# Leaf layers of a hard-routed tree network: the third tree's scatter in the leaves' block, the last additions in pieces, DRAM rows ordered by partition

## The chip, the cores and the metric

The kernel runs on one core of one Trainium2 chip. The metric is the time of one launch in device microseconds (us), from runs that are timed without a profile; beside them stands one execution that was profiled. Engine names are those of the profile: PE is the matrix engine (PEld its weight loads), DVE the vector engine, ACT the scalar engine, POOL the GpSimd engine, SP the engine that does little but issue DMAs. A name with a q (SPq, POOLq) is an engine's sequencer, which issues DMAs, waits and drains.

## The reference, cut to what matters

The model has eight layers on `x` of 2 x 1024 tokens with 128 features (attention, experts, attention, tree layers, attention, experts, attention, a binary linear layer). The change touches the tree layers alone, the fourth. There each token walks down a binary tree of depth 8 by the sign of a dot product at each node, and the leaf that it reaches holds its own small network of 16 hidden units:

```python
for _ in range(DEPTH):
    logit = jnp.einsum('bsd,bsd->bs', x, nw[node]) + nb[node]
    node = 2 * node + 1 + (logit > 0).astype(jnp.int32)
leaf = node - NN
h = act(jnp.einsum('bsd,bsdl->bsl', x, w1[leaf]) + b1[leaf])
return jnp.einsum('bsl,bsld->bsd', h, w2[leaf]) + b2[leaf]
```

This is done with three trees for `q`, `k` and `v` (relu) on the normed input, then attention with them, `y = xn + att`, then a fourth tree (gelu), and `y + tree(y)` is added to `x`.

## The kernel before, in words

`program` (L2272) runs the stages one after the other; the tree stage is L2312 to L2327. It calls `leaf_layers` (L1615) twice: first with T = 3 trees (names that begin with `f3q`), and after `single_attention` (L2067) with T = 1 (`f3f`). Then a block of its own (L2322) adds `xn` and `q` to `x` (L2325, L2327). `recycle` (L49) and a layer norm follow.

`leaf_layers` has two blocks. A block is a set of programs, one for each engine, that synchronise by semaphores; at its end each engine drains (on POOL this is the row "POOLq DRAIN") and all meet at a barrier before the next block.

**Routing block** (scope `t`, L1639 to L1826). SP loads the node weights and clears the table `slots` in DRAM with 4 T DMAs (L1683). For each tree PE makes all logits (L1695), DVE turns them into a leaf and into a place for every token (L1731 to L1812): tokens are ranked within tiles of 8 leaves, and `slot_of` (L1812, a cast of 128 x 16 numbers) is the row of `slots` that a token goes to. POOL waits for `routed` of a tree and for the clearing, then scatters that tree's rows with 16 indirect DMAs of 128 rows each (L1823; a row is 128 features and 8 numbers, 544 bytes), and at the end waits until all have landed (L1826).

**Leaves' block** (scope `l`, L1829 to L2064). The slots of all trees are worked off in groups of 4 x 128 rows: 12 groups a tree, 36 in `f3q`, 12 in `f3f`. For group k:

- SP waits for `out_full` (group k - 4 is through PE), loads the group's rows (L1877, `block_rows`, buffers q = k mod 4), then two of the four 128 x 257 weight tiles, whose index it reads from `tile_of` (L1866, L1868), and stores the results of group k - 4 (L1885).
- PE turns the rows (L1906, waits for `rows_in`), turns the mask (L1910, waits for DVE's copy L2000), then does hidden units and mask of group k - 1 (L1920, L1926) and the output of group k - 2 (L1935).
- ACT copies the turned rows (L1963), issues the other two weight tiles of group k + 1 (L1868), and applies the activation to group k - 1 (L1971).
- DVE casts the mask (L2000), copies it (L2005), multiplies (L2013, group k - 1) and copies the output (L2022, group k - 2).
- POOL, beside all this, gathers each tree's output biases `b2` into `outs[n]` (L2056, 16 indirect DMAs), waits until that tree's groups are stored (L2060), and gathers the tree's results back in the order of the tokens (L2062, 16 indirect DMAs). DVE, after its loop, waits for a tree's 32 gathers and adds 128 x 2048 numbers (L2049).

Rows are numbered in DRAM so that a group's row c of partition p lies at c * 128 + p; a group's load and store therefore move 512 pieces of 544 and 512 bytes:

```python
sp.dma_start(block_rows[:, q, :, :],
             slots[bass.ds(k * 4 * P, 4 * P), :].rearrange("(c p) n -> p c n", p=P)
             ).then_inc(rows_in[q], 16)
```

Of the kernel before, what the change touches and what calls it, by code (L numbers as in the profile page):

```python
# [7 lines left out]
ACT = mybir.ActivationFunctionType  # L8
# [4 lines left out]
P = 128  # L13
B, S, D = 2, 1024, 128
NT = B * S // P
TB = S // P
W = 512
NG = B * S // W
# [1593 lines left out]
                    add(NG - 1)  # L1612


def leaf_layers(nc, name, y_tok, yT, outs, w, act_fn, consts):  # L1615

# [6 lines left out]
    BLOCKS = NT + TILES  # L1625
    GROUPS = len(outs) * BLOCKS // 4
    ROW = D + SUB
    T = len(outs)
    I32 = mybir.dt.int32
    slots = nc.dram_tensor(f"{name}_slots", [T * BLOCKS * P, ROW], F32, kind="Internal").ap()  # L1630
    results = nc.dram_tensor(f"{name}_results", [T * BLOCKS * P, D], F32, kind="Internal").ap()
    with Scope(nc, name) as outer:
        rows = outer.sb("rows", [P, T, NT, ROW])
        slot_of = outer.sb("slot_of", [P, T, NT], I32)
# [4 lines left out]
        with Scope(nc, name + "t") as m:  # L1639
# [16 lines left out]
            place = m.sb("place", [P, NT, TILES])  # L1656
            spot = m.sb("spot", [P, 3, NT])
            by_sub = m.sb("by_sub", [P, NT, SUB])
            l_ps = m.ps("l_ps", [P, 4, W])
            rank_ps = m.ps("rank_ps", [P, 2, W])  # L1660
            count_ps = m.ps("count_ps", [P, 2, W])
            loaded = m.sem("loaded")
            cleared = m.sem("cleared")
# [8 lines left out]
            with nc.Block() as block:  # L1672
# [46 lines left out]
                def _(dve):  # L1719
# [7 lines left out]
                    for n in range(T):  # L1727
# [81 lines left out]
                        dve.drain()  # L1809
                        nc.vector.tensor_reduce(spot[:, 2, :], place[:], AX_X, ALU.add)  # L1810
                        dve.drain()
                        nc.vector.tensor_copy(slot_of[:, n, :], spot[:, 2, :]).then_inc(routed, 1)  # L1812

                @block.gpsimd
                def _(pool):
                    pool.wait_ge(rows_copied, T)
                    for n in range(T):

                        pool.wait_ge(routed, n + 1)

                        pool.wait_ge(cleared, 16 * 4 * T)
                        for t in range(NT):
                            nc.gpsimd.indirect_dma_start(slots,  # L1823
                                                         bass.IndirectOffsetOnAxis(slot_of[:, n, t:t + 1], 0),
                                                         rows[:, n, t, :], None).then_inc(moved, 16)
                    pool.wait_ge(moved, 16 * NT * T)  # L1826


        with Scope(nc, name + "l") as m:  # L1829
# [29 lines left out]
            out_copied = m.sem("out_copied")  # L1859
            stored = [m.sem(f"stored{r}") for r in range(R)]  # L1860
            gathered = [m.sem(f"gathered{n}") for n in range(T)]
            LOOPS = GROUPS // Q

            def load_weights(engine, k, q, which):
# [6 lines left out]
            with nc.Block() as block:  # L1871
                @block.sync
                def _(sp):
                    def load(k, q):

                        sp.wait_ge(out_full, k + 1)
                        sp.dma_start(block_rows[:, q, :, :],  # L1877
                                     slots[bass.ds(k * 4 * P, 4 * P), :].rearrange("(c p) n -> p c n", p=P)
                                     ).then_inc(rows_in[q], 16)

                        load_weights(sp, k, q, (0, 1))

                    def store(k, r):
                        sp.wait_ge(out_copied, k + 1 + R)
                        sp.dma_start(results[bass.ds(k * 4 * P, 4 * P), :].rearrange("(c p) n -> p c n", p=P),  # L1885
                                     result[:, r, :, :]).then_inc(stored[r], 16)

                    sp.dma_start(ident_bf[:], consts["ident_bf"]).then_inc(const_in, 16)
                    sp.dma_start(widen[:], consts["widen"]).then_inc(const_in, 16)
                    for q in range(Q):  # L1890
                        load(q, q)
                    with sp.Fori(1, LOOPS) as i:
                        for q in range(Q):
                            load(Q * i + q, q)
                            store(Q * i + q - Q, q % R)
                    for q in range(Q):
                        store(GROUPS - Q + q, q % R)

# [96 lines left out]
                @block.vector  # L1995
                def _(dve):
                    def dve_sub(k, i, q):

                        dve.wait_ge(rows_in[q], 16 * (i + 1))
                        nc.vector.tensor_copy(sub_ones[:, q % R, :, :],  # L2000
                                              block_rows[:, q, :, D:ROW]).then_inc(sub_ready, 1)

                    def dve_turned(k, q):
                        dve.wait_ge(sub_out, k + 1)
                        nc.vector.tensor_copy(sub_turned[:, q % R, :], s_ps[:, 0:P]).then_inc(sub_copied, 1)  # L2005

                    def dve_own(k, q):
                        r = q % R
                        dve.wait_ge(active_done, k + 1 + R)
                        dve.wait_ge(mask_full, k + 1)  # L2010

                        dve.wait_ge(out_full, k + 1 + Q - R)
                        nc.vector.tensor_tensor(own[:, r, :], active[:, r, :], m_ps[:, r, :],  # L2013
                                                ALU.mult).then_inc(own_done, 1)

                    def dve_out(k, times, q):
                        r = q % R
                        dve.wait_ge(out_full, k + 1 + Q)
                        if not (isinstance(times, int) and times == 0):

                            dve.wait_ge(stored[r], 16 * times)
                        nc.vector.tensor_copy(result[:, r, :, :].rearrange("p c n -> p (c n)"),  # L2022
                                              o_ps[:, r, :]).then_inc(out_copied, 1)

                    def body(i, first):
                        for q in range(Q):
                            k = Q * i + q
                            dve_sub(k, i, q)
                            dve_turned(k, q)
                            if not (first and q == 0):  # L2030
                                dve_own(k - 1, (q - 1) % Q)
                            if not (first and q < 2):
                                dve_out(k - 2, 2 * i + q // 2 - 1, (q - 2) % Q)

                    dve.sem_inc(active_done, R)
                    dve.sem_inc(own_done, R)
                    dve.sem_inc(out_full, Q)
                    dve.sem_inc(out_copied, R)
                    dve.sem_inc(y_copied, 1)
                    body(0, True)  # L2040
                    with dve.Fori(1, LOOPS) as i:
                        body(i, False)
                    dve_own(GROUPS - 1, Q - 1)
                    dve_out(GROUPS - 2, GROUPS // 2 - 1, Q - 2)
                    dve_out(GROUPS - 1, GROUPS // 2 - 1, Q - 1)

                    for n in range(T):
                        dve.wait_ge(gathered[n], 32 * NT)
                        nc.vector.tensor_tensor(outs[n][:], outs[n][:], rows[:, n, :, 0:D], ALU.add)  # L2049

                @block.gpsimd
                def _(pool):

                    for n in range(T):
                        for t in range(NT):
                            nc.gpsimd.indirect_dma_start(outs[n][:, t, :], None, w["b2"],  # L2056
                                                         bass.IndirectOffsetOnAxis(leaf_of[:, n, t:t + 1], 0)
                                                         ).then_inc(gathered[n], 16)
                        for r in range(R):
                            pool.wait_ge(stored[r], 16 * (BLOCKS // 4 // R) * (n + 1))  # L2060
                        for t in range(NT):
                            nc.gpsimd.indirect_dma_start(rows[:, n, t, 0:D], None, results[0:(n + 1) * BLOCKS * P, :],  # L2062
                                                         bass.IndirectOffsetOnAxis(slot_of[:, n, t:t + 1], 0)
                                                         ).then_inc(gathered[n], 16)  # L2064


def single_attention(nc, name, xn, yT, q_tok, k_tok, v_tok, consts):  # L2067
# [204 lines left out]
def program(nc, a, out, stages=range(8)):  # L2272
    Scope.SPENT = []
    with Scope(nc, "all") as m:
# [37 lines left out]
        if 3 in stages:  # L2312
# [3 lines left out]
            with Scope(nc, "s3") as t:  # L2316
# [1 line left out]
                trees = [{n: a[f"f3_{k}_{n}"] for n in ("nw", "nb", "w12", "b2")} for k in ("qkv", "f")]  # L2318
                leaf_layers(nc, "f3q", xn, xT_h, (q, k, v), trees[0], ACT.Relu, consts)
                single_attention(nc, "a3", xn, xT_h, q, k, v, consts)  # L2320
                leaf_layers(nc, "f3f", xn, xT_h, (q,), trees[1], ACT.Gelu, consts)
                with nc.Block() as block:  # L2322
                    @block.vector
                    def _(dve):
                        nc.vector.tensor_tensor(x[:], x[:], xn[:], ALU.add)  # L2325
                        dve.drain()
                        nc.vector.tensor_tensor(x[:], x[:], q[:], ALU.add)  # L2327
        if 4 in stages:
            recycle(nc)
            wide_attention(nc, "a4", x, xT_h, [a[k] for k in ("a4_wq", "a4_wk", "a4_wv", "a4_wo", "a4_bo")],  # L2330
# [82 lines left out]
```

## Time and profile before

| what | value |
|---|---|
| timed runs | 3778.16 us median of 3 (3769.72 to 3779.87) |
| profiled execution, its own time | 3767.45 us |
| its span, first to last instruction | 3765.4 us |
| busy in the span: PE, DVE, ACT, POOL | 84%, 64%, 47%, 9% |
| `f3q` routing block, 1193.8 to 1318.6 us | 124.8 us; DVE 82.21, POOL 49.73 busy |
| `f3q` leaves' block, 1318.6 to 1523.3 us | 204.7 us; PE 129.62, POOL 92.15 busy |
| `f3f` routing block, 1607.8 to 1670.5 us | 62.7 us; DVE 28.75, POOL 15.43 busy |
| `f3f` leaves' block and additions, 1670.5 to 1764.9 us | 94.4 us; PE 43.70, POOL 30.31 busy |

How to read it: the first rows are the whole program, the last four the stretches that the change touches, 486.6 us in all. The layers lie one behind the other with barriers between, so what a stretch loses or gains moves everything behind it. A row of the timeline gives start, duration, engine, line, operation, what is written and read, and in brackets how long the engine sat idle before and what ended that.

### The profile page before, as it was taken

To read this page: it belongs to the slowest core of one execution; us is meant where nothing else is said; L and a number is where in the kernel's file an instruction comes from. 1 tells how busy PE (TensorE), PEld (TensorE's weight loads), DVE (VectorE), ACT (ScalarE), POOL (GpSimd) and SP (SyncE) were. 2 spreads that over 40 slices of the span, in tenths; PEclk is the share of its full clock that TensorE was granted. 3 is DMA by queue.
4 is the path that set the end of the run, shared out by engine and by line. 5 is a ranking of instruction groups with operands and counts; after the bars stand their busy time and mean duration, and the time that the engine had idled before them with its cause. 6 is when DMAs were issued, how large, how long until landed. Compare 5 with 4: busy or idle time off the path is not lost. (4 is left out here: it accounts for less than half of the span.)

```text
span 3765.4 us, 58759 instructions
## 1 busy us (share of the span) xinstructions
PE 3169.7 (84%) x21542; PEld 1463.5 (39%) x21546; DVE 2394.5 (64%) x4132; ACT 1770.7 (47%) x3303; POOL 328.1 (9%) x503
## 2 busy tenths in 40 slices
PE   5998855599995276734999999999899899999997
PEld 2444312223332155622444444444344344444443
DVE  4775884588884633333566666667545577777776
ACT  2665310247773032412566666666222466666663
POOL 1110000200001535132000000000000000000000
PEclk7998977789998688867999999999999899999998
DMA  3001017410002187034000000000200000000000
GB/s 102 27 27 37 5 45 172 106 54 27 15 1 116 36 247 224 6 105 135 18 13 13 7 13 13 13 7 7 76 30 20 30 12 12 11 11 11 11 12 14
DMA packets 133981, 173.14 MB, mean 46 GB/s; under 512 B 19032, under 2 KB 104168, under 8 KB 131048
## 3 DMA queue, kind: packets, MB, share of 16 engines
q1 hardware_dynamic: 111696, 140.62, 12.7%
q10 hardware_dynamic: 15936, 16.83, 1.6%
q0 software_dynamic: 6144, 12.86, 1.1%
q8 instruction: 140, 2.29, 0.2%
q14 instruction: 65, 0.53, 0.0%
HBM read 110.55 MB, written 42.53 MB: 41 GB/s over the span
## 5 line engine op out<-in xcount | busy, mean ns | idle before, releaser
L903 DVE TENSOR_REDUCE a_neg_max<-a_s_ps 128x1 f32<-128x1024 f32 x512 | 627.0, 1225 | 174.9 <-PE a_s_ps L765 174.6
L871 ACT ACTIVATE a_probs<-a_s_ps,a_neg_max 128x1024 f32<-128x1024 f32 x512 | 572.9, 1119 | 13.0 <-DVE a_neg_max L903 13.0
L765 PE MATMUL a_s_ps<-a_keys,a_q_own 64*128 64x512 f32 x1024 | 554.8, 622 | 25.3 <-issue 14.7
L835 PE MATMUL a_o_ps<-a_probsT,a_values 128*64 128x512 f32 x2048 | 564.3, 615 | 0.0
L913 DVE COPY a_probsT<-a_t_ps 128x512 f32<-128x512 f32 x512 | 354.0, 691 | 329.3 <-PE a_t_ps L848 329.2
L765 PE MATMUL a_s_ps<-a_keys,a_q_swap 64*128 64x512 f32 x1024 | 554.9, 622 | 0.0
L882 ACT COPY a_probsT<-a_t_ps 128x512 f32<-128x512 f32 x512 | 299.5, 585 | 494.0 <-PE a_t_ps L848 487.2
L848 PEld LDWEIGHTS a_t_ps<-all_ident,a_probs 64*128 64x128 f32 x8192 | 295.5, 138 | 417.7 <-issue 412.5
L848 PE MATMUL a_t_ps<-all_ident,a_probs 64*128 64x64 f32 x8192 | 365.3, 229 | 0.4 <-DVE a_probsT L913 0.3
L518 DVE TENSOR_REDUCE a2m_part_max<-a2m_m_ps 128x1 f32<-128x512 f32 x512 | 318.4, 683 | 50.7 <-PE a2m_m_ps L366 46.7
L487 ACT ACTIVATE a2m_probs<-a2m_s_ps 128x512 f32<-128x512 f32 x512 | 265.7, 603 | 131.9 <-PE a2m_s_ps L391 131.8
L518 DVE TENSOR_REDUCE a0m_part_max<-a0m_m_ps 128x1 f32<-128x512 f32 (+3 forms) x384 | 188.7, 550 | 76.5 <-PE a0m_m_ps L366 50.9
L487 ACT ACTIVATE a0m_probs<-a0m_s_ps 128x512 f32<-128x512 f32 (+3 forms) x384 | 169.5, 493 | 129.8 <-PE a0m_s_ps L394 98.3
L835 PEld LDWEIGHTS a_o_ps<-a_probsT,a_values 128*64 128x64 f32 x2048 | 112.4, 135 | 285.1 <-issue 261.4
L366 PE MATMUL a2m_m_ps<-a2m_ks,a2m_qs 72*128 72x512 bf16 x512 | 202.1, 399 | 11.7 <-DMA a2m_qs<-a_q_parts 10.1
L391 PE MATMUL a2m_s_ps<-a2m_qs,a2m_ks 75*128 75x512 bf16 x512 | 193.9, 387 | 9.1 <-DMA a2m_qs<-a2m_shift_parts 6.3
L765 PEld LDWEIGHTS a_s_ps<-a_keys,a_q_own 64*128 64x128 f32 x1024 | 157.8, 192 | 32.1 <-issue 29.2
L927 DVE SCALAR_TENSOR_TENSOR all_x<-a_misc,a_recip,all_x 128x128 f32<-128x128 f32 x512 | 144.3, 344 | 29.6 <-PE a_misc L806 14.4
L806 PEld LDWEIGHTS a_misc<-a_wo_all,a_sums 128*128 128x128 f32 x1024 | 123.9, 191 | 100.3 <-issue 94.1
L765 PEld LDWEIGHTS a_s_ps<-a_keys,a_q_swap 64*128 64x128 f32 x1024 | 157.8, 192 | 0.0
L806 PE MATMUL a_misc<-a_wo_all,a_sums 128*128 (+1 forms) x1024 | 148.3, 288 | 2.7 <-ACT a_sums L892 2.7
L391 PE MATMUL a0m_s_ps<-a0m_qs,a0m_ks 75*128 75x512 bf16 (+3 forms) x384 | 128.3, 343 | 18.4 <-DMA a0m_qs<-a0m_shift_parts 16.3
(429 smaller groups left out, 4181.0 us busy)
## 6 DMA issues: line engine op xcount, KB each, us to landing
f1f_gates<-f_fs SPq DMA_DIRECT2D x64, 256.0 KB, 9.3
a_q_swap<-a_q_own SPq DMA_DIRECT2D x64, 256.0 KB, 3.6
f3q_slots<-f3qt_zeros SPq DMA_DIRECT2D x12, 816.0 KB, 10.3
f3ql_block_rows<-f3q_slots SPq DMA_DIRECT2D x36, 272.0 KB
f3ql_w<-in_f_qkv_w ACTq DMA_DIRECT2D x72, 128.5 KB, 2.9
f3ql_w<-in_f_qkv_w SPq DMA_DIRECT2D x72, 128.5 KB, 3.4
f3q_results<-f3ql_result SPq DMA_DIRECT2D x36, 256.0 KB, 3.8
f_gates<-f_gate_rows SPq DMA_DIRECT2D x8, 912.0 KB
```

The costliest lines, as they stand in the source:

```text
L366: mm = nc.tensor.matmul(m_ps[:, i % BANKS, 0:end], qs[u % R][0:ROWS, Q, j, qq * P:(qq + 1) * P], ks[u % R][0:ROWS, j, c * W:c * W + end], ...
L391: mm = nc.tensor.matmul(s_ps[:, i % BANKS, lo:W], ks[u % R][:, j, k * P:(k + 1) * P], qs[u % R][:, Q, j, lo:W], start=True, stop=not diagonal)
L487: nc.scalar.activation(probs[:, t % 2, j, lo:W], s_ps[:, i % BANKS, lo:W], ACT.Exp, scale=SCALE).then_inc(exp_done, 1)
L518: nc.vector.tensor_reduce(part_max[:, h % 2, c, 4 * j + qq:4 * j + qq + 1], m_ps[:, i % BANKS, 0:width(Q, qq, c)], AX_X, ALU.max, negate=T ...
L765: mm = nc.tensor.matmul(s_ps[:, n % 2, half * W:(half + 1) * W], q[half], keys[b][half * DH:(half + 1) * DH, 0 if shared_keys else e, :], ...
L806: mm = nc.tensor.matmul(misc[:, c * P:(c + 1) * P], sums[:, at % 2, c * P:(c + 1) * P], rhs, start=True, stop=True)
L835: mm = nc.tensor.matmul(o_ps[half * DH:(half + 1) * DH, :], values[vb][:, kt, 0:DH] if shared_keys else values[vb][:, kt, e * DH:(e + 1) * ...
L848: mm = nc.tensor.transpose(t_ps[:, half, kt * DH:(kt + 1) * DH], probs[rows, (n - 1) % 4, kt * P:(kt + 1) * P], consts["ident_sb"][rows, r ...
L871: nc.scalar.activation(probs[:, n % 4, :], s_ps[:, n % 2, :], ACT.Exp, bias=neg_max[:, n % 4:n % 4 + 1], accum_out=den[:, at % 4, n % 4:n ...
L882: nc.scalar.copy(probsT[:, group % 2, :, c * P:c * P + DH], t_ps[:, 0, :].rearrange("p (k n) -> p k n", n=DH)).then_inc(moved[0], 1)
L903: nc.vector.tensor_reduce(neg_max[:, n % 4:n % 4 + 1], s_ps[:, n % 2, :], AX_X, ALU.max, negate=True).then_inc(max_ready, 1)
L913: nc.vector.tensor_copy(probsT[:, group % 2, :, c * P + DH:(c + 1) * P], t_ps[:, 1, :].rearrange("p (k n) -> p k n", n=DH)).then_inc(moved ...
```

## The change

Four edits, all in `leaf_layers` and its second call:

1. With T trees, only the first `EARLY = max(1, T - 1)` are scattered in the routing block. In `f3q` the third tree's 16 scatters are POOL's first work in the leaves' block (semaphore `last_moved`); SP's loop is cut in two, 24 groups and 12 groups, and waits for `last_moved` between them. With T = 1 nothing is moved.
2. `slot_of` gets the bits of the old number in another order, by seven integer operations of DVE where there was one cast, so that a partition's four rows of a group lie side by side; a group's load and store are then 128 pieces of 2176 and 2048 bytes.
3. The last tree's addition is made in four pieces of four token tiles, each behind the four gathers that it needs (`last_in[g]`).
4. In `f3f` the additions of `xn` and `q` to `x` are DVE's work before the last pieces, and the pieces go into `x`; the block at L2322 is gone.

```diff
+    EARLY = max(1, T - 1)
...
-                        nc.vector.tensor_copy(slot_of[:, n, :], spot[:, 2, :]).then_inc(routed, 1)
+                        nc.vector.tensor_copy(linear[:], spot[:, 2, :])
+                        dve.drain()
+                        nc.vector.tensor_scalar(pieces[:, 0, :], linear[:], P - 1, 2, ALU.bitwise_and,
+                                                ALU.logical_shift_left)
+                        nc.vector.tensor_scalar(pieces[:, 1, :], linear[:], 7, 3, ALU.logical_shift_right,
+                                                ALU.bitwise_and)
+                        nc.vector.tensor_scalar(pieces[:, 2, :], linear[:], 9, 9, ALU.logical_shift_right,
+                                                ALU.logical_shift_left)
+                        dve.drain()
+                        nc.vector.tensor_tensor(pieces[:, 0, :], pieces[:, 0, :], pieces[:, 1, :], ALU.bitwise_or)
+                        dve.drain()
+                        nc.vector.tensor_tensor(slot_of[:, n, :], pieces[:, 0, :], pieces[:, 2, :],
+                                                ALU.bitwise_or).then_inc(routed, 1)
...
                     pool.wait_ge(rows_copied, T)
-                    for n in range(T):
-
+                    pool.wait_ge(cleared, 16 * 4 * T)
+                    for n in range(EARLY):
                         pool.wait_ge(routed, n + 1)
-
-                        pool.wait_ge(cleared, 16 * 4 * T)
                         for t in range(NT):
...
-                    pool.wait_ge(moved, 16 * NT * T)
+                    pool.wait_ge(moved, 16 * NT * EARLY)
...
-                        sp.dma_start(block_rows[:, q, :, :],
-                                     slots[bass.ds(k * 4 * P, 4 * P), :].rearrange("(c p) n -> p c n", p=P)
+                        sp.dma_start(block_rows[:, q, :, :].rearrange("p c n -> p (c n)"),
+                                     slots[bass.ds(k * 4 * P, 4 * P), :].rearrange("(p c) n -> p (c n)", p=P)
                                      ).then_inc(rows_in[q], 16)
...
-                    with sp.Fori(1, LOOPS) as i:
+                    loops = EARLY * BLOCKS // 4 // Q
+                    with sp.Fori(1, loops) as i:
                         for q in range(Q):
                             load(Q * i + q, q)
                             store(Q * i + q - Q, q % R)
+                    if loops < LOOPS:
+                        sp.wait_ge(last_moved, 16 * NT)
+                        with sp.Fori(loops, LOOPS) as i:
+                            for q in range(Q):
+                                load(Q * i + q, q)
+                                store(Q * i + q - Q, q % R)
...
-                    for n in range(T):
+                    for n in range(T - 1):
                         dve.wait_ge(gathered[n], 32 * NT)
                         nc.vector.tensor_tensor(outs[n][:], outs[n][:], rows[:, n, :, 0:D], ALU.add)
+                    dve.wait_ge(bias_in, 16 * NT)
+                    if onto is not None:
+                        x, xn = onto
+                        nc.vector.tensor_tensor(x[:], x[:], xn[:], ALU.add)
+                        dve.drain()
+                        nc.vector.tensor_tensor(x[:], x[:], outs[T - 1][:], ALU.add)
+                        dve.drain()
+                    to = outs[T - 1] if onto is None else x
+                    for g in range(NG):
+                        tiles = slice(4 * g, 4 * g + 4)
+                        dve.wait_ge(last_in[g], 64)
+                        nc.vector.tensor_tensor(to[:, tiles, :], to[:, tiles, :], rows[:, T - 1, tiles, 0:D], ALU.add)
 
                 @block.gpsimd
                 def _(pool):
+                    if EARLY < T:
+                        for t in range(NT):
+                            nc.gpsimd.indirect_dma_start(slots,
+                                                         bass.IndirectOffsetOnAxis(slot_of[:, T - 1, t:t + 1], 0),
+                                                         rows[:, T - 1, t, :], None).then_inc(last_moved, 16)
+                        pool.wait_ge(last_moved, 16 * NT)
```

The store at L1885 is changed as the load is; the bias gathers of the last tree count on `bias_in` and its result gathers on `last_in[t // 4]`.

## Rows read from the trace of the kernel before

**Rows 1.** The page's head: span of the profiled execution.

```profile
span 3765.4 us, 58759 instructions
```

**Rows 2.** Timeline, end of the `f3q` routing block: DVE, POOL, SP.

```profile
1282.88 0.96 POOL L1823 DMA_INDIRECT f3q_slots<-f3q_rows,f3q_slot_of  x1 [0.30 <-issue]
...
1285.84 0.18 DVE L1789 TENSOR_TENSOR f3q_leaf_of<-f3qt_spot 128x16 int32<-128x16 f32 x1
1285.93 0.22 DVE L1791 TENSOR_TENSOR_SCAN f3qt_some<-f3qt_some 128x32 f32<-128x32 f32 x1
...
1292.51 0.17 DVE L1812 CAST f3q_slot_of<-f3qt_spot 128x16 int32<-128x16 f32 x1
...
1311.92 0.96 POOL L1823 DMA_INDIRECT f3q_slots<-f3q_rows,f3q_slot_of  x1 [0.30 <-issue]
1318.64 0.34 SPq L1888 DMA_DIRECT2D f3ql_ident_bf<-in_ident_bf  x1
```

**Rows 3.** POOL's drains, by line: `f3q` and `f3f` routing, `f3q` and `f3f` leaves (ns).

```profile
L1672 POOLq DRAIN  x1: 3983/3983/3983, 1314.4 to 1314.4; - x1
...
L1672 POOLq DRAIN  x1: 1366/1366/1366, 1669.0 to 1669.0; - x1
...
L1871 POOLq DRAIN  x1: 22059/22059/22059, 1501.1 to 1501.1; - x1
...
L1871 POOLq DRAIN  x1: 15697/15697/15697, 1743.0 to 1743.0; - x1
```

**Rows 4.** Timeline, `f3q` leaves' block: POOL's gathers and DVE's additions.

```profile
1391.28 0.95 POOL L2062 DMA_INDIRECT f3q_rows<-f3q_results,f3q_slot_of  x1 [52.15 <-DMA f3q_results<-f3ql_result]
...
1493.37 2.28 DVE L2049 TENSOR_TENSOR s_k_tok<-s_k_tok,f3q_rows 128x2048 f32<-128x2048 f32 x1
1494.20 2.27 POOL L2062 DMA_INDIRECT f3q_rows<-f3q_results,f3q_slot_of  x1 [7.40 <-DMA f3q_results<-f3ql_result]
...
1514.29 0.95 POOL L2062 DMA_INDIRECT f3q_rows<-f3q_results,f3q_slot_of  x1 [0.30 <-issue]
1516.75 2.29 DVE L2049 TENSOR_TENSOR s_v_tok<-s_v_tok,f3q_rows 128x2048 f32<-128x2048 f32 x1 [21.10 <-DMA f3q_rows<-f3q_results,f3q_slot_of]
```

**Rows 5.** Timeline, end of `f3f`: gathers, addition, and the block at L2322.

```profile
1736.15 0.94 POOL L2062 DMA_INDIRECT f3f_rows<-f3f_results,f3f_slot_of  x1 [45.10 <-DMA f3f_results<-f3fl_result]
...
1754.90 0.95 POOL L2062 DMA_INDIRECT f3f_rows<-f3f_results,f3f_slot_of  x1 [0.30 <-issue]
1757.39 2.29 DVE L2049 TENSOR_TENSOR s_q_tok<-s_q_tok,f3f_rows 128x2048 f32<-128x2048 f32 x1 [24.32 <-DMA f3f_rows<-f3f_results,f3f_slot_of]
1759.98 2.29 DVE L2325 TENSOR_TENSOR all_x<-all_x,all_xn 128x2048 f32<-128x2048 f32 x1 [0.30 <-PEq L1871]
1762.36 2.29 DVE L2327 TENSOR_TENSOR all_x<-all_x,s_q_tok 128x2048 f32<-128x2048 f32 x1
```

**Rows 6.** Timeline, `f3q` loop: DVE's cast, one a group (4, 6 and 34).

```profile
1342.01 0.17 DVE L2000 CAST f3ql_sub_ones<-f3ql_block_rows 128x32 bf16<-128x32 f32 x1
...
1350.33 0.17 DVE L2000 CAST f3ql_sub_ones<-f3ql_block_rows 128x32 bf16<-128x32 f32 x1
...
1476.59 0.22 DVE L2000 CAST f3ql_sub_ones<-f3ql_block_rows 128x32 bf16<-128x32 f32 x1
```

**Rows 7.** PE's waits: `f3q` loop, its last group, `f3f` loop (us, times, longest).

```profile
PE f3ql_y_ps L1906 <- DMA f3ql_block_rows<-f3q_slots: 4.6, 9, 1.2
...
PE f3ql_y_ps L1906 <- DMA f3ql_block_rows<-f3q_slots: 2.2, 1, 2.2
...
PE f3fl_y_ps L1906 <- DMA f3fl_block_rows<-f3f_slots: 1.7, 3, 0.8
```

**Rows 8.** Busy and DMA share, 1340 to 1480 us (PEclk, DMA share, GB/s last).

```profile
1340.00:1480.00 140.00, 106.83 (x780) 86.48 (x778) 50.66 (x125) 53.82 (x158) 55.23 (x59) 0.96 0.93 264
```

**Rows 9.** DMA queue q1 from 1340 to 1480 us, and in the clearing, 1197 to 1222 us.

```profile
q1 hardware_dynamic: 41618, 24.91, 61.4%
...
q1 hardware_dynamic: 2063, 10.21, 99.0%
```

More of the change, by code:

```diff
@@ L1612, in _, with leaf_layers @@
                     add(NG - 1)
-def leaf_layers(nc, name, y_tok, yT, outs, w, act_fn, consts):
+def leaf_layers(nc, name, y_tok, yT, outs, w, act_fn, consts, onto=None):
     DEPTH, NL, LW = 8, 256, 16
@@ L1658, in leaf_layers @@
             by_sub = m.sb("by_sub", [P, NT, SUB])
+            linear = m.sb("linear", [P, NT], I32)
+            pieces = m.sb("pieces", [P, 3, NT], I32)
             l_ps = m.ps("l_ps", [P, 4, W])
@@ L1861, in leaf_layers @@
             gathered = [m.sem(f"gathered{n}") for n in range(T)]
+            last_moved = m.sem("last_moved")
+            bias_in = m.sem("bias_in")
+            last_in = [m.sem(f"last_in{g}") for g in range(NG)]
             LOOPS = GROUPS // Q
@@ L1884, in store @@
                         sp.wait_ge(out_copied, k + 1 + R)
-                        sp.dma_start(results[bass.ds(k * 4 * P, 4 * P), :].rearrange("(c p) n -> p c n", p=P),
-                                     result[:, r, :, :]).then_inc(stored[r], 16)
+                        sp.dma_start(results[bass.ds(k * 4 * P, 4 * P), :].rearrange("(p c) n -> p (c n)", p=P),
+                                     result[:, r, :, :].rearrange("p c n -> p (c n)")).then_inc(stored[r], 16)
                     sp.dma_start(ident_bf[:], consts["ident_bf"]).then_inc(const_in, 16)
@@ L2057, in _ @@
                                                          bass.IndirectOffsetOnAxis(leaf_of[:, n, t:t + 1], 0)
-                                                         ).then_inc(gathered[n], 16)
+                                                         ).then_inc(gathered[n] if n < T - 1 else bias_in, 16)
                         for r in range(R):
@@ L2063, in _ @@
                                                          bass.IndirectOffsetOnAxis(slot_of[:, n, t:t + 1], 0)
-                                                         ).then_inc(gathered[n], 16)
+                                                         ).then_inc(gathered[n] if n < T - 1 else last_in[t // 4], 16)
 def single_attention(nc, name, xn, yT, q_tok, k_tok, v_tok, consts):
@@ L2320, in program @@
                 single_attention(nc, "a3", xn, xT_h, q, k, v, consts)
[L2321 to L2327, printed above, removed]
+                leaf_layers(nc, "f3f", xn, xT_h, (q,), trees[1], ACT.Gelu, consts, onto=(x, xn))
         if 4 in stages:
```

## The prediction

> **What bounds the kernel now.** I read the windows of the stage, the timeline at its three seams (end of routing, end of each leaves' block), the drains by line, and for the loop the waits and the DMA shares. The layers stand behind one another with barriers, so only what ends a block last counts. The span is 3765.4 us [rows 1] and the profiled execution 3767.45 us, 10.7 below the median of the timed runs, 3778.16.
>
> *End of routing.* The reader is to see a gap without compute: DVE's last cast ends at 1292.68, POOL's last scatter at 1312.88, SP's first DMA of the next block is at 1318.64 [rows 2]. The gap is 16 scatters of 0.96 + 0.30 us, about 1.5 us to land, and POOL's drain of 3.98 [rows 3].
>
> *The drain.* Four POOL drains are longer than anything else at their seams [rows 3]. That of `f3q`'s leaves' block ends at 1501.1 + 22.06 = 1523.16, 7.92 after the last gather's end at 1515.24 [rows 4]; that of `f3f`'s at 1758.70, 2.85 after 1755.85 [rows 5]. Behind 48, 16, 96 and 32 indirect DMAs of their block they take 3.98, 1.37, 7.92 and 2.85 us: 0.083 to 0.089 for each. I take it that a drain pays per indirect DMA issued since the last one. So at the end of `f3q` DVE's addition of `v`, over at 1519.04 [rows 4], is not last: the drain is, by 4.1 us.
>
> *The loop.* From group 4 to group 34 there are 30 periods in 134.58 us, 4.49 each; an undisturbed pair takes 8.32, 4.16 each [rows 6]. DMA is busy 93% [rows 8]; PE waits for a group's rows 4.6 us in nine groups, 2.2 at the last one, 1.7 in `f3f` [rows 7]. The rest is a chain over PE, ACT and DVE that the change leaves alone.
>
> **The change part by part.**
>
> *New bit order.* Six more operations a tree, on DVE, which leads the routing. A follower that is not drained starts 0.09 us on (1285.84 to 1285.93), a small operation takes 0.17 to 0.18 [rows 2], and a drained follower starts 0.09 after the end of the one before (1759.98 + 2.29 to 1762.36 [rows 5]). Cast, three shifts, two ors: 0.26 + 0.09 + 0.09 + 0.26 + 0.27 + 0.18 = 1.15, less the old cast's 0.17: about +1.0 a tree. Integer operations with two steps are not in the trace; the bounds are 0.5 (six starts of 0.09) and 2. `f3q` pays 3.0, `f3f` 1.0.
>
> *Third tree's scatter moved.* Routing of `f3q` now ends with DVE, at 1292.68 + 3.0 = 1295.7, and the next block starts some 0.3 later, as DVE does between 1759.68 and 1759.98 [rows 5]: 1296.0 in place of 1318.64, **-22.6**. POOL must be through by then: tree two's last scatter ends at 1283.84 [rows 2] + 2.0, lands at 1287.3, and 32 x 0.084 = 2.7 of drain end at 1290.0, hidden with 5.7 us to spare. Even the full 3.98 would be hidden.
>
> *The scatter's new place.* It is POOL's first work: 16 x 1.26 + 1.5 = 21.7 us ahead of the bias gathers. Those are followed by a wait of 52.15 us for the first tree's stores [rows 4], which swallows it. SP's loads queue behind the wait for `last_moved`, first that of group 24, which comes after group 20 is through PE, over 80 us into the block at 4.49 a group: nothing. Before the last gathers POOL waits another 7.40 us [rows 4], so it stays behind the loop.
>
> *Rows by partition.* A group's load and store are 272 + 256 KB, 33.8 KB for each of 16 DMA engines. In the loop q1 moves 24.91 MB in 61.4% of 140 us: 18.1 GB/s an engine; in the clearing, with rows of 6.5 KB, 10.21 MB in 99% of 25 us: 25.8 [rows 9]. At that rate 1.87 us a group become 1.31: 0.56 of DMA time freed, as much as PE's mean wait (4.6 over nine). No row shows 2 KB pieces, so the bounds are wide: nothing, and every period at 4.16 with `f3f`'s waits gone, 36 x 0.33 + 1.7 = 13.6. I take three quarters of PE's visible waits, 0.75 x (4.6 + 2.2 + 1.7) = **-6.4**: the pieces are nearer to the clearing's than to the old ones, but 16 more scatters share the queues with groups that had them to themselves.
> The Trainium skill (DMA: Bandwidth & Descriptors, Specifications) puts the least transfer for line rate at 512 bytes; by it 544 would gain nothing. The trace speaks against it, 18.1 to 25.8.
>
> *Last addition in pieces, `f3q`.* It gains nothing, for the drain is last. It costs: the first gather took 2.27 us where others take 0.95, beside an addition that ran on until 1495.65 [rows 4], 1.32 more for 1.45 of overlap. Three of the four pieces, of about 2.29 / 4 + 0.08 = 0.65 us, now run while POOL gathers. I take 0.5 each, +1.5; bounds 0 and 2.0. The drain is behind 112 indirect DMAs in place of 96: 16 x 0.083 = +1.3. Sum **+2.8**.
> The Trainium skill (SBUF — State Buffer, Who interferes with whom) says that a DVE instruction with two SBUF inputs and a GpSimd instruction that reads SBUF exclude each other for a whole instruction. The row agrees (2.27 us); by it alone the pieces cost the full 2.0 and the sum is half a microsecond higher in each call.
>
> *`f3f`'s end.* DVE is free from 1757.39 - 24.32 = 1733.07 [rows 5]. The two additions to `x` then run to 1737.7, into the first gather (1736.15): as in `f3q` it ends about 0.8 after them, at 1738.5 in place of 1737.09, +1.4. Pieces +1.5. The last gather ends at 1755.85 + 2.9 = 1758.8, the drain at 1761.6. DVE's last piece, 1.5 us of landing and 0.65 later, is over at 1761.0, so the drain sets the end. Before it was 1762.36 + 2.29 = 1764.65 [rows 5]: **-3.0**. Had the additions hidden free of charge it would be -5.9.
>
> *Sum.* -22.6 - 6.4 + 2.8 + 1.0 - 3.0 = **-28.2**. Against the profiled execution that is 3739.3; against the median 3778.16 it is 3750.0, and that is the forecast, as a median is what will be measured.
>
> **The rivals.**
>
> *The loop keeps its period.* The longest waits of the loop run over ACT and DVE, and 4.6 us of 140 is little; a freed DMA engine may only idle. For it: PE 107 of 140 us busy [rows 8]. Against it: DMA 93% busy. Then -28.2 + 6.4 = -21.8: 3756.
> The Trainium skill's line rate from 512 bytes, named above, would make it this case.
>
> *The loop runs free of DMA.* Every period falls to 4.16. For it: a late row delays ACT's copy, and behind it the weights that ACT issues and its activation, so a wait costs more than PE shows. Then -28.2 + 6.4 - 13.6 = -35.4: 3743.
>
> *The loop slows (slower than before).* At 93% the DMA engines are nearly full, and pieces of 2 KB hold an engine four times as long as pieces of 544 bytes; if weight pieces from SP's and ACT's queues wait behind them, PE's hidden matmul (L1920) waits for weights. Without the loop's gain the sum is -21.8, shared by 48 groups 0.45 a group: from a period of 4.94 on the kernel is slower than before. At 0.8 a group it would be +16.6: 3795. Against it: the bytes are the same, and q1 moves large rows faster [rows 9].
>
> That the scatter's move does nothing at the seam would need POOL to be last there still, with 5.7 us against it; I give it no chance of its own.
>
> **How the numbers follow.** Forecast 0.57, the loop unchanged 0.20, free of DMA 0.15, slowed 0.08. A measurement of this kernel can tell about 0.3%, 11.3 us, from no change. The first three cases lie beyond it. Of the last, 0.04 is a loss of 0.22 to 0.69 a group, which is within 11.3, 0.03 a larger one and 0.01 a smaller one: slower 0.03, same 0.04, faster 0.57 + 0.20 + 0.15 + 0.01 = 0.93. The range takes in the second and third cases, 3743 to 3756, and beyond them the spread of the runs shown, 8.4 below the median and 1.7 above, with 4 on top for the integer operations and the unmeasured pieces: 3735 to 3762.
>
> **What would show it.** Right: `f3q`'s leaves' block starts about 22 us earlier, right behind DVE's last or; POOL's drain in routing is over some 5 us before; DVE's new operations take about 1.15 us a tree; periods near 4.3; the drain behind 112 ends about 9.3 us after the last gather; gathers beside additions take 1.4 us and more; the end of `f3f` lies some 25.5 us after the first gather's start (28.5 before). Wrong: a drain that does not grow with the number of indirect DMAs, periods that stay or grow, a first gather that waits for the bias gathers, gathers that stay at 0.95 beside the pieces (then the two ends give 3 us more).

## The result and the profile after

The changed kernel took **3754.05 us** (median of 11 runs, 3745.63 to 3765.70) against 3778.16 (median of 11): a ratio of 0.9926 [0.9913, 0.994], which is 28 us less [23, 33]; the two medians alone lie 24.1 apart. The forecast was 3750, the range 3735 to 3762. The profiled execution took 3755.79 us.

```profile
span 3754.0 us, 58787 instructions
```

Its time doesn't compare directly with the one before: here `f3q` started 4.5 us later (1198.35 against 1193.87), before anything the change touches. So I compare stretches. `f3q`, from its first DMA to the first weight load of the attention behind it (`a3`), is 17.4 us shorter (312.1 for 329.5), and `f3f`, from its first DMA to that of the next stage, 5.8 (152.7 for 158.5).

First the seam at the end of `f3q`'s routing, from the timeline of the changed kernel (start, duration, engine, line, operation; answers to [rows 2]):

```profile
1300.30 0.18 DVE L1816 CAST f3qt_linear<-f3qt_spot 128x16 int32<-128x16 f32 x1
1300.55 0.17 DVE L1818 TENSOR_SCALAR f3qt_pieces<-f3qt_linear 128x16 int32<-128x16 int32 x1
...
1301.20 0.18 DVE L1827 TENSOR_TENSOR f3q_slot_of<-f3qt_pieces 128x16 int32<-128x16 int32 x1
...
1301.65 0.34 SPq L1905 DMA_DIRECT2D f3ql_ident_bf<-in_ident_bf  x1
...
1302.33 0.95 POOL L2091 DMA_INDIRECT f3q_slots<-f3q_rows,f3q_slot_of  x1 [8.98 <-POOLq L1676]
```

The gap of 26 us is gone: SP's first DMA stands 0.27 us behind DVE's last or. POOL begins the third scatter in the new block. The new order takes six operations, the cast included (the description of the change counts seven, and the prediction six more than before, where it is five more); they take 1.08 us. From `f3q`'s first DMA to the leaves' block it is 103.30 us; before it was 124.77.

The drains of the changed kernel, by line (ns, start): end of `f3q`'s routing, of its leaves, of `f3f`'s leaves (answers to [rows 3]).

```profile
L1676 POOLq DRAIN  x1: 2677/2677/2677, 1294.9 to 1294.9; - x1
...
L1888 POOLq DRAIN  x1: 23502/23502/23502, 1486.7 to 1486.7; - x1
...
L1888 POOLq DRAIN  x1: 17350/17350/17350, 1728.9 to 1728.9; - x1
```

Behind 32 indirect DMAs the drain takes 2.68 us and is over 3.8 us before DVE is (5.7 were forecast), so it is hidden. At `f3q`'s end, behind 112, it ends at 1510.2, 9.2 after the last gather (7.9 behind 96 before).

The tail of `f3q` in the changed kernel's timeline:

```profile
1479.22 2.29 DVE L2073 TENSOR_TENSOR s_k_tok<-s_k_tok,f3q_rows 128x2048 f32<-128x2048 f32 x1
1479.86 2.46 POOL L2104 DMA_INDIRECT f3q_rows<-f3q_results,f3q_slot_of  x1 [5.59 <-DMA f3q_results<-f3ql_result]
...
1487.62 0.95 POOL L2104 DMA_INDIRECT f3q_rows<-f3q_results,f3q_slot_of  x1 [0.30 <-issue]
1487.75 0.69 DVE L2085 TENSOR_TENSOR s_v_tok<-s_v_tok,f3q_rows 128x512 f32<-128x512 f32 x1 [6.25 <-DMA f3q_rows<-f3q_results,f3q_slot_of]
...
1500.09 0.94 POOL L2104 DMA_INDIRECT f3q_rows<-f3q_results,f3q_slot_of  x1 [0.30 <-issue]
```

The gather that finds `k`'s addition running takes 2.46 us; the one beside the first piece takes 0.95. The same pattern stands at `f3f`'s end: first gather 2.57 beside `x`'s additions, all others 0.94 or 0.95. Its end, now the drain's, lies 24.2 us behind the first gather's start; before, it was the end of the last addition, 28.5 behind.

The loop is what missed. In the changed kernel, from group 4 to group 34, PE's waits for rows (us, times, longest) and the window (length, busy times, PEclk, DMA share, GB/s):

```profile
PE f3ql_y_ps L1930 <- DMA f3ql_block_rows<-f3q_slots: 7.0, 10, 2.0
```

```profile
1324.00:1462.30 138.30, 103.57 (x748) 83.32 (x746) 49.74 (x122) 51.42 (x150) 66.29 (x71) 0.96 0.89 265
```

PE waits 7.0 us where it waited 4.6 [rows 7], although DMA is less busy (0.89 for 0.93 [rows 8]). POOL is busier, 66 us in 138 for 55 in 140. The third scatter itself has landed about when group 4 begins. What is new beside the next groups are the first tree's 16 bias gathers, which the scatter has pushed back: they begin 23.3 us into the block, where it was 0.7 (first one after and before, from the two timelines):

```profile
1324.93 0.98 POOL L2098 DMA_INDIRECT s_q_tok<-in_f_qkv_b,f3q_leaf_of  x1 [2.72 <-DMA f3q_slots<-f3q_rows,f3q_slot_of]
```

```profile
1319.38 0.98 POOL L2056 DMA_INDIRECT s_q_tok<-in_f_qkv_b,f3q_leaf_of  x1 [6.50 <-POOLq L1672]
```

From the block's start to DVE's last copy it is 175.45 us, before 172.61.

### The profile page after: what moved, and what is told of

Its sections match the earlier page's. It is cut to its first block and busy times, and to the rows that moved or that the text cites. A ratio compares the mean times of both kernels' runs of the same rounds, so it can differ in the third digit from the quotient of the medians.

```text
span 3754.0 us, 58787 instructions
## 1 busy us (share of the span) xinstructions
PE 3178.8 (85%) x21542; PEld 1469.2 (39%) x21546; DVE 2400.0 (64%) x4158; ACT 1771.3 (47%) x3303; POOL 330.6 (9%) x503
## 5 line engine op out<-in xcount | busy, mean ns | idle before, releaser
L487 ACT ACTIVATE a2m_probs<-a2m_s_ps 128x512 f32<-128x512 f32 x512 | 265.7, 603 | 132.0 <-PE a2m_s_ps L391 131.7
```

The lines of the kernel that those rows point to most:

```text
L487: nc.scalar.activation(probs[:, t % 2, j, lo:W], s_ps[:, i % BANKS, lo:W], ACT.Exp, scale=SCALE).then_inc(exp_done, 1)
```

## The experiments

The loop took 2.8 us more where 5.1 less was forecast. A first theory (A): the row order works, but the third tree's 16 scatters cost the loop 8 us. Its rivals: the row order gives nothing (B), or one profiled execution says little about the loop (C).

**Scatter back.**

```diff
-    EARLY = max(1, T - 1)
+    EARLY = T
```

> The changed kernel with the third tree's scatter back in the routing block (rows by partition and the ends stay). The loop of f3q (start of the leaves' block to DVE's last copy) took 172.6 us before and 175.4 after, where a gain of about 5 was forecast. Theory A (the row order works, but the 16 scatters that now run beside the loop's transfers cost it some 8 us): with the scatter out of the loop it takes 165 to 169; routing 126 to 128 from f3q's first DMA to the leaves' block; the whole 3777 - 8 = about 3769. Theory B (the row order gives f3q's loop nothing or hurts it by 3, and the scatter costs it nothing): loop 173 to 176, the whole 3754 + 24 = about 3778. Theory C (the loop differs by some us from one execution to the next): loop anywhere from 170 to 177, and the runs of the kernels of this call that share a loop differ by as much.

3771.73 us, 0.9981 [0.9964, 0.9998]; routing 129.06 (1 us over what was expected), loop 167.76. That is A's case. Routing shows the move alone: 129.06 against 103.30 is 25.8 us.

**Rows back in the old order.**

```diff
-                        nc.vector.tensor_copy(linear[:], spot[:, 2, :])
...
+                        nc.vector.tensor_copy(slot_of[:, n, :], spot[:, 2, :]).then_inc(routed, 1)
...
-                                     slots[bass.ds(k * 4 * P, 4 * P), :].rearrange("(p c) n -> p (c n)", p=P)
+                                     slots[bass.ds(k * 4 * P, 4 * P), :].rearrange("(c p) n -> p c n", p=P)
```

With the cast, the five operations behind it go, and the store is edited like the load.

> The changed kernel with the rows in the old order (plain cast, load and store in 4 pieces a partition), the scatter and the ends as changed. Theory A: without the row order the loop of f3q with the scatter beside it takes 178 to 181 (172.6 + 8), that of f3f 62.5 instead of 60.8, the bits save 1.1 in f3q and 0.7 in f3f: the whole about 3754 + 5 = 3759. Theory B (the order gives nothing or hurts): loop of f3q 172 to 174, the whole 3749 to 3752. Theory C: between them, with no order among the kernels.

3747.07 us, 0.9914 [0.9893, 0.9936]; routing 99.14, loops 171.64 and 61.07. A's 178 to 181 didn't come, and the bits save 4.2 us of routing where 1.1 was expected. By the time alone the row order even costs 7 us.

**Ends back.**

```diff
-                        nc.vector.tensor_tensor(to[:, tiles, :], to[:, tiles, :], rows[:, T - 1, tiles, 0:D], ALU.add)
+                    nc.vector.tensor_tensor(outs[T - 1][:], outs[T - 1][:], rows[:, T - 1, :, 0:D], ALU.add)
```

`x`'s two additions go back to a block of their own.

> The changed kernel with the last additions whole again and x's two additions in a block of their own behind f3f. Theory A (a piece that begins after a gather costs it nothing; POOL's drain sets the end in f3q): end of f3q unchanged (last gather 1.3 us apart from the others as now, the whole addition hidden by the drain of 23.5 us), end of f3f longer by some 4.2 (28.5 against 24.3 from first gather to next stage, but the first gather is 0.95 instead of 2.57): the whole about 3758. Rival (each piece slows the gather beside it, 1.5 us in f3q and in f3f, as the prediction had it): f3q's gathers 19.5 us instead of 21.0, the whole 3755. The loop of f3q is that of the changed kernel: a second look at it, 174 to 177 by A.

3754.79 us, 0.9939 [0.9917, 0.996]. `f3f` from its first DMA to the next stage is 157.50 us, against 152.70. Its first gather, in that kernel's timeline, with no addition ahead of it:

```profile
1712.11 0.94 POOL L2096 DMA_INDIRECT f3f_rows<-f3f_results,f3f_slot_of  x1 [43.16 <-DMA f3f_results<-f3fl_result]
```

`f3q`'s gathers take 21.19 us without pieces and 21.17 with them: the pieces cost nothing, the rival falls. And the loop, unchanged from the changed kernel's, took 168.62 us, not 174 to 177. So one execution of this loop can be off by several us, and A had been built on one.

**Drains in the loop's shadow.**

```diff
+                        pool.drain()
                         for r in range(R):
                             pool.wait_ge(stored[r], 16 * (BLOCKS // 4 // R) * (n + 1))
```

> The changed kernel with a drain of POOL behind each tree's 16 bias gathers, ahead of its wait for the last stores. Theory D (a drain costs 0.083 us for each indirect DMA issued since the last drain: 112 ahead of f3q's end, 32 ahead of f3f's): the drain at f3q's end is then behind 16 gathers, ends 1.4 to 2.8 us after the last of them instead of 9.2, DVE's last piece is the last, and a3 starts some 6.5 us earlier; f3f's end 0.6 earlier: the whole about 3747. Rival (the drain waits for what lies in the queues, so that it ends as late as now, or the inner drains hold POOL up in the loop as long as they save): a3 starts as now, within 1 us, the whole 3753 to 3756.

3744.51 us, 0.9908 [0.9887, 0.993]. The end of `f3q` in that kernel, drains by line and timeline:

```profile
L1888 POOLq DRAIN  x1: 16520/16520/16520, 1482.4 to 1482.4; - x1
```

```profile
1495.76 0.94 POOL L2105 DMA_INDIRECT f3q_rows<-f3q_results,f3q_slot_of  x1 [0.30 <-issue]
...
1498.27 0.69 DVE L2085 TENSOR_TENSOR s_v_tok<-s_v_tok,f3q_rows 128x512 f32<-128x512 f32 x1 [4.28 <-DMA f3q_rows<-f3q_results,f3q_slot_of]
```

The drain now ends at 1498.9, 2.2 after the last gather instead of 9.2, and level with DVE's last piece (1498.96). From DVE's last copy to `a3`'s first weight load it is 26.46 us for 33.38: 6.9 saved, 6.5 expected. `f3f`'s drain, 0.7 earlier, fits too. What was drained once isn't paid again.

**The loop, sixteen times.** Four kernels cross the row order with the scatter's place (the edits of the first two experiments). They leave out every stage but the two leaf layers, which run four times over.

> Only f3q's and f3f's leaf layers, four times over (the layer norm ahead of them once; attention and all other stages left out, so that the output is not the reference's), in the changed kernel's form: rows by partition, third tree's scatter in the leaves' block. The reference point of this set of four. From the full kernel: four times (routing 103.3 + loop 168.6 to 175.5 + end about 33 + 152.7), about 1830 to 1860 us in all with the transfers around it. Four looks at f3q's loop in one execution: if they differ by several us among themselves, one look in the full kernel cannot size a part of the change that is worth 5.

> As the first of this set, with the third tree's scatter in the routing block. Routing + 25.7 a copy by the full kernel's rows (129.06 against 103.30). If the scatter beside the loop costs the loop nothing: 4 x 25.7 = 103 us more than the first kernel of the set. If it costs the loop 3 to 8 us (theory A): 4 x (25.7 - 3 to 8) = 70 to 91 more, and f3q's loops are shorter by 3 to 8 in the mean of four.

> As the first of this set, with the rows in the old order (plain cast, four pieces a partition). The bits save 4.2 in f3q and about 1.0 in f3f a copy. If the row order gives the loops nothing (theory B): 4 x 5.2 = 21 us less than the first kernel, loops equal within 1 us in the mean of four. If it gives them what the prediction had (5.1 in f3q, 1.3 in f3f): 4 x (6.4 - 5.2) = 5 more, loops longer by 5.1 and 1.3. If it works only while the scatter is elsewhere: less by 21 here, but more by 5 between the two kernels with the scatter in the old place.

> As the first of this set, with the old row order and the scatter in the routing block. Theory B with a scatter that costs the loop nothing: 103 - 21 = 82 us more than the first kernel. Row order as predicted and scatter free: 103 + 5 = 108 more. Theory A (row order worth 5 to 6 a loop here, lost again where the scatter runs beside the loop): 70 to 91 more than the first kernel, and 5 more than the second.

The windows of `f3q`'s four loops, group 4 to 34 (length, busy times, PEclk, DMA share, GB/s), with new rows and the scatter in its new place, the leaves' block:

```profile
158.90:295.60 136.70, 104.34 (x746) 84.07 (x746) 49.51 (x123) 51.77 (x150) 66.96 (x71) 0.95 0.89 269
622.70:758.50 135.80, 102.90 (x752) 83.59 (x750) 49.33 (x122) 52.28 (x151) 66.64 (x71) 0.96 0.90 271
1079.00:1213.00 134.00, 101.06 (x751) 81.12 (x750) 49.38 (x123) 52.24 (x151) 67.50 (x72) 0.99 0.91 277
1537.30:1671.40 134.10, 100.19 (x755) 81.21 (x753) 49.29 (x123) 51.45 (x150) 67.59 (x73) 0.99 0.91 275
```

Old rows and old place:

```profile
181.90:318.40 136.50, 104.50 (x750) 84.83 (x750) 49.30 (x122) 51.92 (x151) 52.83 (x56) 0.95 0.93 262
669.00:803.30 134.30, 102.17 (x751) 82.21 (x750) 49.33 (x123) 52.35 (x151) 52.83 (x56) 0.97 0.94 266
1145.30:1279.40 134.10, 100.91 (x754) 81.11 (x752) 48.78 (x123) 52.33 (x151) 52.16 (x56) 0.99 0.94 267
1625.00:1764.50 139.50, 106.46 (x750) 86.94 (x750) 49.52 (x123) 51.32 (x150) 54.23 (x58) 0.93 0.91 258
```

Within a kernel the length follows the granted clock: in the last kernel 134.1 us at 0.99 and 139.5 at 0.93 of the 2.4 GHz level. So windows are compared at one clock. At 0.99 those of new rows and old place are 131.7 to 132.0 us, one of them

```profile
1152.40:1284.30 131.90, 99.73 (x752) 80.81 (x750) 49.52 (x122) 51.97 (x151) 52.24 (x56) 0.99 0.90 270
```

against 134.1 with old rows, and 134.0 and 134.1 with the new place: with the scatter in routing the new order is worth 2.1 to 2.4 us, and the new place takes as much back. (With old rows in the new place the two windows at 0.99 are 133.8 and 136.6.) PE's waits for rows vary less than the lengths. Those of the third copy, in the order of the table below, one row from each of the four kernels:

```profile
PE q2l_y_ps L1930 <- DMA q2l_block_rows<-q_slots: 6.4, 14, 0.8
```

```profile
PE q2l_y_ps L1930 <- DMA q2l_block_rows<-q_slots: 4.1, 6, 1.0
```

```profile
PE q2l_y_ps L1918 <- DMA q2l_block_rows<-q_slots: 7.4, 12, 2.8
```

```profile
PE q2l_y_ps L1918 <- DMA q2l_block_rows<-q_slots: 7.0, 12, 1.2
```

| rows, scatter in | median of 5 runs | `f3q` routing, mean of 4 | `f3q` loop, mean (range) | PE's waits for rows, each copy | their mean |
|---|---|---|---|---|---|
| new, leaves' block | 1873.89 | 104.25 | 169.4 (166.7 to 173.3) | 6.7, 5.6, 6.4, 5.6 | 6.1 |
| new, routing | 1965.28 | 130.57 | 166.7 (165.3 to 168.6) | 3.8, 5.0, 4.1, 2.8 | 3.9 |
| old, leaves' block | 1877.79 | 102.05 | 170.7 (168.4 to 175.1) | 8.5, 8.9, 7.4, 8.5 | 8.3 |
| old, routing | 1971.48 | 127.12 | 170.1 (166.0 to 174.3) | 6.8, 5.4, 7.0, 5.5 | 6.2 |

The two effects add: the row order takes 2.2 to 2.3 us from PE's waits in either place, the scatter in the leaves' block puts 2.2 on with either order. About half of the 2.2 (1.2 with new rows, 1.1 with old) lies in groups 4 to 8, while the bias gathers run that the scatter pushed back; group 4 itself, behind the scatter, begins no later with it. That those gathers are the cause is likely but not shown, and where the other half comes from isn't shown either. In the full kernels, one execution each, the same waits don't order so clearly: 4.6 with old rows and old place, 6.0 with new rows and old place, 4.1 to 8.1 in five with both new, 7.0 and 8.1 with old rows and new place.

Of what was expected, the first kernel is 14 us over its 1830 to 1860. The second takes 91.4 more (103 for a scatter that costs the loop nothing, 70 to 91 by A), the third 3.9 more (5 if the rows gave what was predicted, 21 less by B), the fourth 97.6 more (108 with the predicted sizes, 82 by B). So none of the theories hits all of them.

The move is worth 91.4 / 4 = 22.9 us a copy with the new rows and 93.7 / 4 = 23.4 with the old ones: routing gives 26.3 and 25.1; the loop takes some back, and so does the drain at the block's end, which is 1.3 longer behind 112 indirect DMAs than behind 96. The row order nets 3.9 / 4 = 1.0 and 6.2 / 4 = 1.6 us for a pair of `f3q` and `f3f`. As the runs of one kernel differ by 10 to 23 us, that small net is an indication only. Theory A falls: no pair shows a loss of 8, and the gain of the row order doesn't depend on the scatter's place.

**A version with both findings, and the changed kernel again.** The drains; `x`'s first addition at the start of the leaves' block; `k`'s addition in pieces between `v`'s:

```diff
+                    if onto is not None:
+                        nc.vector.tensor_tensor(x[:], x[:], xn[:], ALU.add)
...
-                        nc.vector.tensor_tensor(outs[n][:], outs[n][:], rows[:, n, :, 0:D], ALU.add)
+                        piece(to, T - 1, g)
+                        if T > 1 and g < NG - 1:
+                            piece(outs[T - 2], T - 2, g + 1)
```

> The changed kernel itself once more, on the chip of the two that follow. If f3q's loop differs by some us from one execution to the next (theory C, four looks in one execution of the reduced kernel: 166.7 to 173.3), this one takes 166 to 174 instead of the first look's 175.4, and the whole 3748 to 3758. If 175 is what the changed kernel's loop costs (theory A), 174 to 176 again.

3751.03 us, 0.9925 [0.9902, 0.9948]; loop 174.41. That is just over what C allowed (166 to 174) and inside A's span. Two executions of the changed kernel gave 174 to 175, three of kernels with the same loop 168.6, 169.8 and 168.7 (the last is the kernel that follows). The clock granted from group 4 to 34 is 0.96 and 0.94 in the first two and 0.97 in the three others. By the reduced kernels above that accounts for the length at 0.94 (138.3 us) to within 1 us, but not for the same length at 0.96. I can't tell whether the rest is chance.

> The changed kernel with the drains of POOL behind the bias gathers, x's first addition at the start of f3f's leaves' block, and k's addition cut in four and put between v's pieces, so that no long addition of DVE has begun when the first gather begins. Theory (an addition that has begun holds up the gather that comes after it, one that begins after it costs nothing): the first gather takes 0.95 to 1.2 us instead of 2.46 in f3q and 2.57 in f3f, f3q's end (DVE's last copy to a3) 25 to 26 instead of 33.3, f3f's first gather to next stage 22.0 to 22.7 instead of 24.3: the whole 3754 - 7.5 - 2.2 = about 3744. Rival (first gather is long for another reason, the data just stored): it stays at 2.3 to 2.6 and the whole is that of the drains alone, about 3746.

**3735.95 us, 0.989 [0.9867, 0.9913]**: better than the changed kernel, by 15.1 us where 9.7 was expected. Its `f3q` loop took 168.69 us for 174.41, which none of its edits was meant to change. `f3q`'s end, from DVE's last copy to `a3`'s first weight load, takes 24.99 us for 33.38. Its first gather, and `k`'s first quarter ahead of it, in that kernel's timeline:

```profile
1472.47 0.68 DVE L2080 TENSOR_TENSOR s_k_tok<-s_k_tok,f3q_rows 128x512 f32<-128x512 f32 x1
1473.12 0.95 POOL L2114 DMA_INDIRECT f3q_rows<-f3q_results,f3q_slot_of  x1 [4.07 <-DMA f3q_results<-f3ql_result]
```

`f3f`'s first gather is short as well (0.95), but from its start to the drain's end it takes 22.9 us, where the changed kernel took 24.2 and 22.0 to 22.7 were expected. The timeline of the same kernel shows where the rest went:

```profile
1712.81 0.69 DVE L2080 TENSOR_TENSOR all_x<-all_x,f3f_rows 128x512 f32<-128x512 f32 x1 [6.79 <-DMA f3f_rows<-f3f_results,f3f_slot_of]
1712.89 1.43 POOL L2114 DMA_INDIRECT f3f_rows<-f3f_results,f3f_slot_of  x1 [0.30 <-issue]
...
1718.32 0.69 DVE L2080 TENSOR_TENSOR all_x<-all_x,f3f_rows 128x512 f32<-128x512 f32 x1 [4.82 <-DMA f3f_rows<-f3f_results,f3f_slot_of]
1718.38 1.45 POOL L2114 DMA_INDIRECT f3f_rows<-f3f_results,f3f_slot_of  x1 [0.31 <-issue]
...
1723.87 0.95 POOL L2114 DMA_INDIRECT f3f_rows<-f3f_results,f3f_slot_of  x1 [0.30 <-issue]
1723.90 0.69 DVE L2080 TENSOR_TENSOR all_x<-all_x,f3f_rows 128x512 f32<-128x512 f32 x1 [4.89 <-DMA f3f_rows<-f3f_results,f3f_slot_of]
```

Two pieces begin 0.08 and 0.06 us before a gather, and it takes 0.5 longer; the third begins 0.03 after one, and it costs nothing. A start just before a gather costs nothing either, as at `f3q`'s end in the same kernel, where the piece itself takes 0.77 for 0.69:

```profile
1484.32 0.77 DVE L2080 TENSOR_TENSOR s_v_tok<-s_v_tok,f3q_rows 128x512 f32<-128x512 f32 x1 [3.58 <-DMA f3q_rows<-f3q_results,f3q_slot_of]
1484.36 0.94 POOL L2114 DMA_INDIRECT f3q_rows<-f3q_results,f3q_slot_of  x1 [0.30 <-issue]
```

The 13 traces of this case show one pattern. When an addition has begun 0.05 us or more before a gather, the gather ends no earlier than 0.81 us after the addition does. When it begins 0.04 us or less before the gather, or behind it, the gather takes its 0.94 or 0.95, and a piece takes 0.68 to 0.77.

The Trainium skill (SBUF — State Buffer, SBUF: two separate sides) has a DVE instruction with two SBUF inputs and a GpSimd instruction that reads SBUF exclude each other for the whole instruction, by which starts first. The rows agree where the addition is first. Where the gather is first they don't: the addition isn't held up for the gather's 0.95 us, but for 0.03 at most (0.72 for 0.69).

> As the kernel with drains and moved additions, with the old row order. By the reduced kernels (the row order's net is 1.0 to 1.6 us a pair of f3q and f3f in its favour): 1 us slower than the one with the new order, within the interval. By the earlier pair of full kernels (3754.1 against 3747.1): 7 us faster. If neither 4 us either way is passed, the row order is a draw: what it takes from the loops it gives back in the bits.

3742.06 us, 0.9905 [0.9881, 0.9929]: 6 us slower than with the new order, where the earlier pair said 7 faster. The intervals of both pairs overlap. In the full kernel the row order is a draw within what such runs can tell.

## Why the prediction came out, step by step

The sum was -28.2; the ratio says -28, the medians 24.1 less. It is not right in every step: two misses partly offset each other, which is luck. The median, 3754.05, lies between the forecast of 3750 and the 3756 of the rival in which the loop keeps its period, so the time alone doesn't tell the two apart.

- **Third tree's scatter moved**: -25.6 without the bits; measured 25.8, 26.3 and 25.1. The drain behind 32 was hidden as forecast.
- **New bit order**: +3.0 in `f3q`. 1.08 us for the last tree's six operations, against 1.15. Five pairs of routing times, with and without the bits, give +2.2 to +4.3. In `f3f` they give -0.3 to +1.4 (forecast 1.0).
- **The scatter's new place**, put at nothing, failed: POOL was late for nobody, as argued, and group 4 begins no later. But with the move PE waits 2.2 us more for rows, about half of it in groups 4 to 8, where the bias gathers now run.
- **Rows by partition** failed in size: -5.1 was forecast for `f3q`'s loop, 2.2 to 2.3 us of PE's waits are what the order takes. `f3f`'s loop (-1.3 forecast) came out 0.5 and 2.0 shorter in the two pairs of reduced kernels; in the full ones it is 1.6 shorter than before in the changed kernel, but six executions with the new order span 60.4 to 63.7 us and three with the old 61.1 to 62.5. Freed DMA time (q1's 24.91 MB in 61.4% [rows 9] became 24.34 MB in 54.6% of the 140 us from 1322 on) didn't turn into time for PE at the rate that I took. Together with the scatter, the loop's net in PE's waits is nothing: the rival "the loop keeps its period" describes `f3q`. A steady period longer than before isn't shown: the 175.45 lies 2.8 above one execution of before, and loops of one kernel differ by up to 8.3.
- **Pieces**: 0.5 each was the right price, but only for a piece that begins 0.05 us or more before a gather. In the changed kernel all begin after one: 0 in place of +1.5 in each call. The prediction named gathers that stay at 0.95 beside the pieces as a sign of being wrong, by which the two ends would give 3 us more. They came to +1.2 and -4.3 us (33.38 for 32.14, 24.2 for 28.5), forecast +2.8 and -3.0: 2.9 more.
- **Drain**: behind 112 indirect DMAs 9.3 was forecast, 9.2 measured, and the experiment that drains earlier shows the cause. **Additions ahead of `f3f`'s first gather**: +1.4 forecast, 2.57 for 0.94.

So the loops gave some 5 us less than forecast, going by PE's waits in `f3q` and by the reduced kernels in `f3f`, and the ends those 2.9 more. That leaves about -26, and the rest is within what the runs can tell.

What stays open: the row order's net in the full kernel (7 us one way, 6 the other), why the changed kernel's loop took 174 to 175 us twice, and through what the scatter's new place costs the loop its 2.2 us.

## What to carry to other kernels

Look at what ends a block, drains too: here the cost of POOL's drain could be paid early, in a wait that the engine had anyway, and the block ended 6.9 us sooner. Before a loop's term is sized from one execution, take several; here one kernel's loops differed by more than the term. And work that is moved "off the path" also moves what stood behind it: here 16 gathers came to run beside a loop that used the DMA engines at 90%, and PE's waits grew by 2.2 us, though no engine waited for the moved work itself.

## What was unexpected of the hardware

- POOL's drain at a block's end grows with the indirect DMAs issued since the last drain: 2.68 us behind 32 in routing, 9.2 us past the last gather behind 112, and 2.2 behind 16. That last is more than the 1.37 of `f3f`'s routing block, where all had landed before the drain began; I take the difference for the landing, which no run separates.
- A gather of 0.95 us and an addition of 0.69: whether 0.5 us is lost is decided by a few hundredths of a us between their starts. An addition that leads by 0.05 us holds the gather up until it has ended; one that leads by 0.04 or follows loses at most 0.08 us itself.
